# A two-layer graph network: loads moved ahead of the stages that use them, and the joins' masks turned

## The diff under test

Five parts:

1. A class `EdgeInputs` (`F`) holds the edge stage's input tiles and their semaphores from before `prepare` to the end of `edge_attention`. SyncE issues the weight, bias and first edge-feature loads in `prepare`, ahead of the row stores; GpSimd clears `w2s`, `w2f` and `qw` there; SyncE loads the first segments and floors in tables. The edge stage opens with the query windows.
2. In that opening TensorE does the queries of quarters 0 and 1 between the first and the second half of the hidden layer.
3. `route_experts` gets an `Ahead` and loads the experts' biases and the weights of experts 0 and 1 behind the zero fill.
4. The mask's last two dimensions change places in both joins.
5. In `join_messages` high part and rest stand side by side in one tile `parts`, one matmul of 512 columns takes both; VectorE adds the two halves one after the other; it builds two masks after the second `low` and five after the fourth, in place of seven after the last `qe`.

```diff
@@ def prepare(nc, K, I, F):
             sp.dma_start(prev_i[0:1, 1:W], I["dst"][0:W - 1].rearrange(e3, p=1)).then_inc(dst_in, 16)
+            F.sp_loads(sp)
             sp.wait_ge(step, ROWS)
...
+            F.pool_zeroes(pool)
             pool.wait_ge(row_out, 48)
@@ def node_tables(nc, K, I, F):
+            F.sp_marks(sp)
+class EdgeInputs:
...
+    def sp_marks(self, sp):
+        for h in range(2):
+            self.load_segments(sp, 0, h)
+            self.load_neg(sp, h, h)
+
+    def sp_loads(self, sp):
...
+        for half in range(2):
+            sp.dma_start(self.w1[half * FE:(half + 1) * FE, :], I["L0_gnn_W1"]).then_inc(self.w1_in, 16)
+        load_cols(sp, self.b1[:], I["L0_gnn_b1"], self.w1_in)
+        for h in range(2):
+            self.load_ef(sp, 0, h)
+        sp.wait_ge(self.w2_zeroed, 2)
...
@@ def edge_attention(nc, K, I, F):
-            sp.wait_ge(qw_zeroed, 1)
             for X in range(NW):
                 load_windows(X, X)
...
-            for X in range(NQ):
-                queries(X, X, 0)
+                for X in range(2 * half, 2 * half + 2):
+                    queries(X, X, 0)
             query_scores(0)
-def same_owner(dve, K, drow, mask, made):
-    for k in range(EK):
-        dve.tensor_scalar(mask[:, k].rearrange("e c m -> e (c m)"), drow[:], K.dfirst[:, k:k + 1], None, ALU.is_equal).then_inc(made, 1)
+def same_owner(dve, K, drow, mask, made, ks=range(EK)):
+    for k in ks:
+        dve.tensor_scalar(mask[:, k], drow[:].rearrange("e (c m) -> e m c", m=EK), K.dfirst[:, k:k + 1], None, ALU.is_equal).then_inc(made, 1)
-        mask = sb("mask", [EP, EK, EP, EK], F32R)
+        mask = sb("mask", [EP, EK, EK, EP], F32R)
...
-                    pe.matmul(psS[m % 3][0:EP, 0:JW], mask[:, k, :, m], high[:, k, :], start=k == 0, stop=False)
+                    pe.matmul(psS[m % 3][0:EP, 0:JW], mask[:, k, m, :], high[:, k, :], start=k == 0, stop=False)
@@ def route_experts(nc, K, I, A, weights, bias1, bias2):
+            A.sp_biases(sp, bias1, bias2)
+            for e in range(2):
+                A.sp_weights(sp, e, weights(e))
@@ def join_messages(nc, K, I):
+            owned = 0
             for j in range(ML):
                 dve.wait_ge(query_done, pair(j))
                 dve.tensor_scalar(low[j], turned_part(j), 0.0, None, ALU.min).then_inc(low_ready, 1)
+                if j % 2 == 1:
+                    dve.wait_ge(drow_in, 16)
+                    same_owner(dve, K, drow, mask, masked, range(owned, 5 * j // 2))
+                    owned = 5 * j // 2
...
             def add_base(ks):
                 for k in ks:
                     dve.wait_ge(joined, k + 1)
+                    dve.tensor_tensor(base[:, k, :], base[:, k, :], psS[k % 4][0:EP, D:2 * D], ALU.add).then_inc(rest_added, 1)
+                    dve.wait_ge(rest_added, k + 1)
                     dve.tensor_tensor(base[:, k, :], base[:, k, :], psS[k % 4][0:EP, 0:D], ALU.add).then_inc(base_ready, 1)
...
-                        pe.matmul(psS[m % 4][0:EP, 0:D], mask[:, k, :, m], high[:, k, :], start=k == 0, stop=False)
-                        t = pe.matmul(psS[m % 4][0:EP, 0:D], mask[:, k, :, m], rest[:, k, :], start=False, stop=k == EK - 1)
+                        t = pe.matmul(psS[m % 4][0:EP, 0:2 * D], mask[:, k, m, :], parts[:, k].rearrange("e v d -> e (v d)"),
+                                      start=k == 0, stop=k == EK - 1)
@@ def layer0_experts(nc, K, I):
+        A = Ahead(K, "net0", lambda n, shape, dt=F32: both.enter_context(nc.sbuf_tensor(n, shape, dt)),
+                  lambda n: K.kept.enter_context(nc.semaphore(f"net0_{n}")), 2, EXPERTS, RT)
+        route_experts(nc, K, I, A, weights, bias1, bias2)
+        networks(nc, K, I, "ffn0", EXPERTS, RT, weights, bias1, bias2, ACT.Relu, K.ebuf_d, K.ey_d, count=True, ahead=A)
```

185 lines of the change are left out of this document (92 added, 93 removed).

## The computation

```python
xn = _layernorm(x)
# layer 0, graph: per edge, 8 heads of 32
score = (Q[dst] * K[src]).sum(-1) / sqrt(32) + relu(efeat @ W1 + b1) @ W2 + b2
alpha = segment_softmax(score, dst);  gnn = segment_sum(alpha * V[src], dst) @ Wo + bo
# layer 0, mix: linear attention over all nodes with w_qkv, then h = gelu(. @ w1 + b1) @ w2 + b2
x = x + gnn + mix(xn)
# 8 experts, each node to its best one, 500 places per expert
x = x + prob * (relu(buf @ w1[e] + b1[e]) @ w2[e] + b2[e])
# layer 1: messages over the same edges, segment_sum by dst, a second linear attention
msg = (t1[src] + (xn[src] * xn[dst]) @ W2) / scale;  agg = segment_sum(msg, dst)
x = x + normalize(leaky_relu(t1 + agg + b)) + mix1(xn)
# layer 1: a feed-forward on the 127 best of each row of scores
```

## Baseline

| what | us |
|---|---|
| median of three runs (lowest, highest) | 3033.15 (3027.44, 3035.23) |
| profiled execution | 3028.44 |
| its span | 3026.6 |
| TensorE busy | 2532.6 (84%) |
| VectorE busy | 2241.2 (74%) |
| GpSimd busy | 1431.7 (47%) |
| ScalarE busy | 1278.9 (42%) |
| mean granted TensorE clock | 0.932 of full |

### Its profile

How to read it: one execution, slowest core, us unless ns; L and a number is a source line. 1 busy time by engine, 2 the same in 40 slices (tenths; PEclk the granted TensorE clock), 3 DMA queues, 4 the chain that set the end, 5 groups by cost and what they waited for, 6 DMA issues and landing times. The chain is left out here.

```text
span 3026.6 us, 62501 instructions
## 1 busy us (share of the span) xinstructions
PE 2532.6 (84%) x18451; PEld 1862.3 (62%) x18451; DVE 2241.2 (74%) x4077; ACT 1278.9 (42%) x2915; POOL 1431.7 (47%) x1337
## 2 busy tenths in 40 slices
PE   0795999999999999999565498958999999988368
PEld 0353666666666666666355255547999999987246
DVE  8544888888888888888646377667887887846941
ACT  0341556555655555555412011136555555433111
POOL 4687777777777777777352135044000000015023
PEclk9997999999999999999875699979899999998779
DMA  6226999999999999999322423210000000012131
GB/s 162 68 82 188 276 273 268 269 277 269 276 269 275 270 273 270 269 273 272 95 61 80 129 95 94 75 53 15 17 12 12 11 12 12 12 38 52 48 105 37
DMA packets 245626, 426.92 MB, mean 141 GB/s; under 512 B 54403, under 2 KB 156092, under 8 KB 245345
## 3 DMA queue, kind: packets, MB, share of 16 engines
q0 software_dynamic: 87056, 235.55, 27.7%
q1 hardware_dynamic: 126846, 157.73, 18.0%
q10 hardware_dynamic: 31568, 31.62, 3.1%
HBM read 508.03 MB, written 150.71 MB: 218 GB/s over the span
## 5 line engine op out<-in xcount | busy, mean ns | idle before, releaser
L1105 POOL DMA_INDIRECT edge_kv<-scratch_kv,edge_idx x784 | 892.8, 1139 | 278.5 <-issue 196.2
L1460 PE MATMUL edge_ps_o<-edge_vals,edge_onehot 128*128 128x264 f32 x1568 | 439.5, 403 | 12.2 <-ACT edge_rows L1319 4.0
L2953 PE MATMUL msg_ps_o<-all_fp,msg_at 125*123 125x256 bf16 x3375 | 428.8, 275 | 5.5 <-issue 3.5
L1319 ACT ACTIVATE edge_rows<-edge_ps_o 128x264 f32<-128x264 f32 x784 | 294.9, 391 | 265.9 <-PE edge_ps_o L1460 251.2
L2953 PEld LDWEIGHTS msg_ps_o<-all_fp,msg_at 125*123 125x123 bf16 x3375 | 366.8, 136 | 9.3 <-issue 4.0
L1130 DVE TENSOR_TENSOR edge_prod<-edge_ps_q,edge_kv 128x512 f32<-128x512 f32 x392 | 257.3, 686 | 147.2 <-PE edge_ps_q L1375 135.3
L1460 PEld LDWEIGHTS edge_ps_o<-edge_vals,edge_onehot 128*128 128x128 f32 x1568 | 259.1, 189 | 174.2 <-ACT edge_rows L1319 122.2
L1239 ACT ACTIVATE edge_hid<-edge_ps_h,edge_b 128x512 f32<-128x512 f32 x392 | 247.4, 682 | 167.8 <-PE edge_ps_h L1344 165.4
L1375 PE MATMUL edge_ps_q<-edge_qw,edge_slots 128*128 128x256 bf16 x2352 | 295.0, 276 | 9.5 <-DMA edge_qw<-scratch_qc 9.3
L1375 PEld LDWEIGHTS edge_ps_q<-edge_qw,edge_slots 128*128 128x128 bf16 x2352 | 217.0, 99 | 118.9 <-issue 83.9
L1204 DVE TENSOR_TENSOR edge_vals<-edge_kv,edge_exg 128x1024 f32<-128x1024 f32 x196 | 260.4, 1329 | 1.8 <-ACT edge_exg L1256 1.8
(11 more groups left out here) (602 smaller groups left out, 4368.2 us busy)
## 6 DMA issues: line engine op xcount, KB each, us to landing
edge_qw<-scratch_qc SPq DMA_DIRECT2D x980, 192.0 KB
scratch_part<-edge_rows ACTq DMA_DIRECT2D x196, 396.0 KB
scratch_part<-edge_rows ACTq DMA_DIRECT2D x196, 132.0 KB
edge_ef<-in_edge_t_dram SPq DMA_DIRECT2D x98, 256.0 KB, 4.4
edge_sgb<-scratch_seg SPq DMA_DIRECT2D x98, 256.0 KB, 4.9
ffn_ffn_w<-in_L_ffn_w_dram SPq DMA_DIRECT2D x16, 1024.0 KB, 8.3
edge_kv<-scratch_kv,edge_idx POOLq DMA_INDIRECT x784
scratch_kv<-tab_kvrow SPq DMA_DIRECT2D x25, 250.0 KB
```

The lines of the kernel that those rows point to most:

```text
L1105: pool.indirect_dma_start(kv[p][:, t, :], None, K.kv_d, bass.IndirectOffsetOnAxis(ap=idx[p][:, t:t + 1], axis=0)).then_inc(rows_in[p][q], 16)
L1319: act.activation(rows[q % 2][:, t, :], ps_o[t % 2][:, 0:RW], ACT.Copy).then_inc(row_ready, 1)
L1460: pe.matmul(ps_o[t % 2][:, 0:RW], onehot[q % 2][:, t, :], vals[q % 2][:, t, :], start=True, stop=True).then_inc(out_done, 1)
L2953: m = pe.matmul(ps_o[gl % 3][0:GR, 0:D], at[gl % 3][:, h, :], K.fp[:, h, k, :], start=h == 0 and k == 0, stop=h == NT - 1 and k == 2)
```

## A guess before measuring

TensorE was taken to bound the main loop, DMA engines close behind. Terms -14 + 0 - 4 + 0 - 14 - 5 = -37 took 3028.44 to 2991.4, plus 4.7: 2996; own range 2980 to 3006, with rivals 2979 to 3012.

## On the chip

Run time went down by 0.67%.

Six executions of the changed kernel gave a median of 3009.64 us (3004.51 to 3015.65), six of the kernel before beside them 3026.99 (3025.14 to 3035.23): a ratio of 0.9933 [0.9919, 0.9946], which is -20 us [-25, -16]. The profiled executions differ by 23.9: 3004.51, the shortest of the six, against 3028.44; spans 3002.7 against 3026.6. The forecast was -37, a median of 2996.

The account below looks back on a forecast made before the run.

Parts of the forecast that it names:

- Edge opening, -14: Edge stage opening: earlier loads and memsets remove TensorE's 4.65 and 9.31 us, scores at 276.35; bounds -8 and -18.
- which may cost up to 2: Edge opening: the second group's gathers start some 12 us earlier, not 14, costing up to 2 us.
- Rival A: Edge main loop: DMA engines, not TensorE, pace it, so the edge gain is given back; 3010 us, chance 0.12.
- E: Edge opening: changed order fails, for instance later queries still wait for windows; only 4.65 us stay, 3005; chance 0.06.
- the 9.31 us: Edge opening: TensorE's wait for query rows of windows 2 and 3, said to be queued on SyncE behind mixing weights.
- Preparation, 0: Preparation and tables: 26 moved loads and GpSimd's memsets fit into existing waits and idle time; 0 us, bounds 0 and +3.
- rival D: Preparation: moved loads back up on SyncE, found gathers start 64 us late; 3060 us, chance 0.03.
- First join, -4: First join: turned masks cost VectorE +2.4 us, contiguous weights save TensorE 6.2; net -4, bounds -6.7 and +2.
- rival C: Both joins: VectorE's masks read at 28-byte steps take 1.39 us each; sum -31, 3002 us, chance 0.14.
- Second join, -5: Second join: 49 matmuls of 512 columns replace 98 of 256, masks cost 2.4 us more; -5, bounds -8 and 0.
- Routing and networks, -14: First expert networks: early bias and weight loads let rows land 10.9 us earlier, weight wait of 3.31 goes; bounds -9, -16.
- Rival B: First networks: rows land no earlier, behind GpSimd's scatters or the 5 MB; about -3 there, 3007 us, chance 0.10.

Follow-up runs that it names:

- strides run: Changed kernel plus an unused stage behind the first join, testing masks and weights at several steps: step 2 masks cost nothing extra, steps 4 and 7 took 0.88 to 0.91.

## Afterwards

### Why the prediction was right in part

**Edge opening, -14: the mechanism held, 3 us were given back.** The step that failed is "which may cost up to 2", the cost of the second group's gathers, to which the taken value left nothing. The first sixteen rows land 5.5 us after the issue of their last gather (271.21 to 276.69), within the 6.4 that the working allowed; what it missed is that the second sixteen are issued right behind them, one in 1.26 us, with two bias adds between, while VectorE is ready for them sooner than before. They cost 2.88. That the scores came within 0.2 of the forecast is luck in part. TensorE's work ahead of them, which "stays the same in sum" in the forecast, fell from 21.8 to 18.4 us, mostly because the last query products ran at a granted clock of 1.00 (2.95 us) and not, behind 9.31 us of idle time, at 0.50 (5.30). The gathered rows, which were to land in time, took 3.2 of that back: TensorE waits 5.77 for the scores, in place of 2.53. Rival A, a gain given back by the whole loop, is refuted: what was gained at the exponents (11.2) is there at the stage's end (11.0). So is E, since the later queries no longer wait for a load, and undoing the order costs 2.4 to 4.2 us. That run also corrects the reason given for the 9.31 us. SyncE was free of the mixing weights at 270.42, but issued the load of window 2 only at 272.29, 0.8 us behind the end of the queries that held its buffer; in the run with the order undone the two events lie 0.6 apart. The 3.67 of that run are thus buffers. The other 5.6 are the rows' way: they were used 10.2 us behind that issue in place of 4.65, most likely behind the transfers of the mixing weights (the DMA engines were at 1.07 of their time from 266 to 270, in place of 0.68).

**Preparation, 0: the term was mis-sized.** It came out at +2.8. The sentence that failed is "GpSimd's memsets lie in its 27.79 us of idle time". They did, but VectorE did not have that time: the cast that stands at the head of preparation's chain was held until the clearing ended. The Trainium skill (SBUF — State Buffer, "Who interferes with whom") states that VectorE in its doubled pace and GpSimd exclude each other for a whole instruction, and that a two-source operation is held only by a GpSimd instruction that reads. The trace agrees: 3.03 in place of 0.69 for the cast, and 0.91 each for two-source comparisons beside a clearing, which only writes; no run here has a GpSimd instruction that reads beside one. The loads behaved as the working said only in part: "they fill a wait of SyncE" held for the ten before `mwq`, but the eight `mbq` loads took 10.6 us where the edge opening had shown 5.0, so the first row store was 5 late. The slack of 6.1 took up most of that; 1.3 was left at the first gather. This is rival D's mechanism at less than a tenth of its price.

**First join, -4: the masks' price failed, the matmuls were right.** The masks cost +6.5 in place of the forecast's +2.4, the matmuls gave -6.8 in place of -6.2. The working took 0.95, a two-tensor operation on contiguous values, which is the price without the doubled pace, and set a strided read against it as a rival. Both apply at once: each value in another 16 bytes, and outer dimensions of 7 and 784. Measured is 1.54 a mask (10.75 over seven), above the 1.39 of rival C. Its mechanism happened, and it needed the factor of the forecast as well. The Trainium skill (Advanced Engine Details and Errata, "Memory Cachelines") says that accesses that each fall in another 16-byte line are slower; steps of 1 and 2 at 0.58 and of 4 and 7 at 0.9 agree, and so do the weight loads (98 and 103 ns against 203 to 209).

**Second join, -5: wrong by 6.** The five microseconds that TensorE "stands idle" became 10.50 with masks of 1.54, and after that stand its products ran at half the clock, 4.0 us longer than before; the forecast had put half the clock at the first joins alone, and the joins to begin near 2727, 1 later, where they began 8.1 later in their stage. With straight masks the stage gave -4.7 and -2.9 in two executions. So the masks' price is most of the error again, and it weighs more here since all seven stand between the last query and TensorE. Their place is the rest: with straight masks the idle time is still 5.74 and the products still run at 0.50, and with five of the masks behind the queries the stage gave -6.0.

**Routing and networks, -14: right** (-14.4), with rows 7.2 us after the barrier; the same alone and with the rest. The 7.3 of the forecast was the distance of two landings, taken for the rows' own time from issue to landing, which no row showed: there it was lucky. Rival B is refuted.

**The sum.** The misses are +3 (edges), +3 (preparation and tables), +4 (first join) and +6 (second join), less 0.4 in the networks; together +16. The two stages that the change leaves alone were 2.6 shorter in this execution. That makes -37 into -24, and the ratio's -20 is less far from it than the message stage varies. The median of 3009.64 lies outside the forecast's own range (2980 to 3006) and inside the wide one (to 3012) only because that reaches as far as rival A, which did not happen. Two of its signs of being wrong came: masks above 1 us, and found gathers after 33. Of the 10.1 us that the joins fell short, 6.3 are what rival C had priced; the preparation's share was in its bounds, for the wrong reason.

### What to carry to other kernels

Price a rearranged access with all its penalties at once, and ask whether one engine can turn the data once, off the chain, in place of a strided read in every use, and whether a turn in the write is cheaper than one in the read. A tile that an idle GpSimd clears is free only if VectorE is not held by it meanwhile, as its cast was here: look at what stands on VectorE at the time, not at the idle engine's row. When a wait is removed, follow the stream one group further than the first result, and ask at which clock TensorE will go on behind the wait. Before a stage's length is compared between two runs, look at how far it varies where nothing was changed.

### What was not expected of the hardware

- The granted clock fell to half while TensorE was busy all the time: it is 1.00 in each window until 1618, with 64-column products and weights at steps 1 and 2, and 0.61, then 0.50 behind that, with the weights read at steps of 4 and more (rows of the strides run; the first of these, from 1617.77 on, still ran at 1.00). In the kernel before strided weights did not have that effect: with 272 columns to each, its clock rose to 1.00. What decides between the two was not tried.
- ScalarE pays for the turned read as well: in the strides run two contiguous copies took it 1.60 us and two turned ones 3.16.
- Four loads of one value on each of 32 partitions took SyncE 2.05 and 2.92 us to issue in the edge opening of before, and 5.0 to 7.0 while the DMA engines were filled by the zero fill or the loads of x.
